# Gated attention: the half-exchanged copy of the base written by two 64-partition activations instead of a second projection

### What does this kernel compute?

```python
norm = jnp.linalg.norm(x, axis=-1, keepdims=True) * D ** (-0.5)
xn = x / jnp.maximum(norm, EPS) * g
uv = jax.nn.silu(xn @ uv_w.T)
u = uv[..., :E]; v = uv[..., E:2 * E]; base = uv[..., 2 * E:]      # E = 256, S = 128
base = base[:, :, None, :] * gamma[None, None] + beta
base = _rope_seq(base)          # [x1*cos - x2*sin, x2*cos + x1*sin], x1 and x2 the halves of S
q = base[:, :, 0]; k = base[:, :, 1]
qk = jnp.einsum('bis,bjs->bij', q, k) + w_rel[idx][None]
kernel = jnp.square(jax.nn.relu(qk / sqrt_s))
out = (u * jnp.einsum('bij,bje->bie', kernel, v)) @ o_w.T
return x * res_scale + out
```

### What does the change do?

The second base projection, its weights `uvs` and their two loads are removed. ScalarE reads the one projection three times: once in whole, and twice for 64 partitions, each time written to the other half of the partitions. One signal follows the last of the three, so the counters per chunk go from 6 to 5, and the projection of u waits for all three reads.

```diff
--- before.py
+++ after.py
@@ -16,6 +16,7 @@
 BATCH, SEQ, D = 8, 512, 128
 T = SEQ // P
 S = 128
+HALF_S = S // 2
 E = 256
 LN_EPS = 1e-5
 NORM_EPS = 1e-5
@@ -150,7 +151,6 @@
         xn = sb("xn", [P, SEQ])
         xnT = sb("xnT", [P, SEQ])
         uvw = sb("uvw", [P, 2 * E + S])
-        uvs = sb("uvs", [P, S])
         ow = sb("ow", [P, 2, D])
         res = sb("res", [P, D])
         gb = sb("gb", [P, 8])
@@ -189,8 +189,8 @@
         skip_added = Signal(sem("skip_added"), 1)
         turned = Signal(sem("turned"), 1)
         xnT_ready = Signal(sem("xnT_ready"), 1)
-        projected = Signal(sem("projected"), 6, 2)
-        proj_read = Signal(sem("proj_read"), 6, 2)
+        projected = Signal(sem("projected"), 5, 1)
+        proj_read = Signal(sem("proj_read"), 5, 1)
         roped = Signal(sem("roped"), 1)
         scored = Signal(sem("scored"), T)
         biased = Signal(sem("biased"), T, 1)
@@ -237,7 +237,7 @@
             own.settle()
             pool.affine_select(out=ident[:], in_=ident[:], compare_op=ALU.not_equal, fill=1.0,
                                base=0, pattern=[[-1, P]], channel_multiplier=1).then_inc(s_ident, 1)
-            pool.wait_ge(s_first, 16 * 4)
+            pool.wait_ge(s_first, 16 * 2)
             own.clear()
 
             def find_scales(n):
@@ -290,8 +290,6 @@
 
             act.dma_start(g_sb[:], g.rearrange("(o a) -> o a", o=1).to_broadcast([P, 1])).then_inc(s_first, 16)
             act.dma_start(uvw[:], uv_t).then_inc(s_first, 16)
-            act.dma_start(uvs[:, 0:64], uv_t[:, 2 * E + 64:2 * E + 128]).then_inc(s_first, 16)
-            act.dma_start(uvs[:, 64:128], uv_t[:, 2 * E:2 * E + 64]).then_inc(s_first, 16)
 
             def load(dst, src):
                 act.dma_start(dst, src).then_inc(s_w, 16)
@@ -309,7 +307,7 @@
             load(res[:], res_scale.rearrange("(o a) -> o a", o=1).to_broadcast([P, D]))
             load(toep[:], w_rel)
 
-            act.wait_ge(s_first, 16 * 4)
+            act.wait_ge(s_first, 16 * 2)
             act.activation(first_silu[:], g_sb[:], ACT.Silu)
 
             def read(n, k, dst, slot):
@@ -320,12 +318,12 @@
 
                 if prev is not None:
                     act.wait_ge(roped.sem, roped.at(prev, 1))
-                    read(prev, 4, base[:, 0], 0)
-                    read(prev, 5, base[:, 1], 1)
+                    act.wait_ge(projected.sem, projected.at(prev, 5))
                 else:
-                    for k in range(2):
-                        act.wait_ge(projected.sem, k + 1)
-                        act.activation(base[:, k], psProj[k][:], ACT.Silu).then_inc(proj_read.sem, 1)
+                    act.wait_ge(projected.sem, 1)
+                act.activation(base[:, 0], psProj[0][:], ACT.Silu)
+                act.activation(base[0:HALF_S, 1], psProj[0][HALF_S:S], ACT.Silu)
+                act.activation(base[HALF_S:S, 1], psProj[0][0:HALF_S], ACT.Silu).then_inc(proj_read.sem, 1)
 
             def copy_T(n):
                 act.wait_ge(turned.sem, turned.at(n, 1))
@@ -388,9 +386,9 @@
 
             def rope(n, prev):
                 if prev is None:
-                    dve.wait_ge(proj_read.sem, 2)
+                    dve.wait_ge(proj_read.sem, 1)
                 else:
-                    dve.wait_ge(proj_read.sem, proj_read.at(prev, 6))
+                    dve.wait_ge(proj_read.sem, proj_read.at(prev, 5))
                 own(dve.tensor_tensor(brot[:, 0], base[:, 0], cosT[:], ALU.mult))
                 own(dve.tensor_tensor(brot[:, 1], base[:, 1], sinT[:], ALU.mult))
                 own.settle()
@@ -463,7 +461,7 @@
         @block.tensor
         def _(pe):
             pe.wait_ge(s_ident, 1)
-            pe.wait_ge(s_first, 16 * 4)
+            pe.wait_ge(s_first, 16 * 2)
 
             def turn(n):
                 pe.wait_ge(xn_ready.sem, xn_ready.at(n, 1))
@@ -476,13 +474,10 @@
                 if prev is not None:
                     pe.wait_ge(proj_read.sem, proj_read.at(prev, 3))
                 pe.matmul(psProj[0][:], uvw[:, 2 * E:2 * E + S], xnT[:], start=True, stop=True).then_inc(projected.sem, 1)
-                if prev is not None:
-                    pe.wait_ge(proj_read.sem, proj_read.at(prev, 4))
-                pe.matmul(psProj[1][:], uvs[:], xnT[:], start=True, stop=True).then_inc(projected.sem, 1)
 
             def body(n, last_step):
+                pe.wait_ge(proj_read.sem, proj_read.at(n, 0))
                 for e in range(2):
-                    pe.wait_ge(proj_read.sem, proj_read.at(n, e - 1))
                     pe.matmul(psProj[e][:], uvw[:, e * P:(e + 1) * P], xnT[:], start=True, stop=True).then_inc(projected.sem, 1)
                 for h in range(2):
                     pe.wait_ge(proj_read.sem, proj_read.at(n, h + 1))
```

### What does the profiler show before the change?

One profiled execution on the slowest core, in us unless ns is written; L12 is line 12 of the kernel. 1 busy time (PEld: TensorE's weight loads), 2 busy tenths in 40 slices (PEclk: granted clock), 3 DMA queues, 4 the chain that ended last, 5 costly groups with the idle time before them and its releaser, 6 DMA issues. The chain is left out here.

```text
span 951.8 us, 17616 instructions
## 1 busy us (share of the span) xinstructions
PE 660.9 (69%) x5816; PEld 489.6 (51%) x5816; DVE 591.4 (62%) x1242; ACT 445.7 (47%) x585; POOL 460.9 (48%) x529
## 2 busy tenths in 40 slices
PE   2588888833592399999077888876239609999930
PEld 1244444413492399998034444443238509999920
DVE  3867767666761176666247998966667406666626
ACT  1333436538482177776043223200648506777714
POOL 5842233024777356667133333331378762666640
PEclk9799999975697599999579999988559858999975
DMA  7910000000211213332200000000013112333209
GB/s 209 229 18 0 0 1 0 1 0 9 81 59 53 69 58 92 90 91 69 70 29 23 23 22 22 0 1 0 1 42 88 52 50 61 95 91 90 85 28 264
DMA packets 70426, 53.99 MB, mean 57 GB/s; under 512 B 9040, under 2 KB 63824, under 8 KB 70096
## 3 DMA queue, kind: packets, MB, share of 16 engines
q1 hardware_dynamic: 54864, 30.34, 12.3%
q0 software_dynamic: 9216, 18.96, 5.9%
q10 hardware_dynamic: 6272, 3.68, 1.3%
HBM read 29.80 MB, written 25.26 MB: 58 GB/s over the span
## 5 line engine op out<-in xcount | busy, mean ns | idle before, releaser
L1416 POOL DMA_INDIRECT yt<-ffn_ys,ffn_xg x160 | 162.3, 1015 | 110.0 <-DVE ffn_ys L1617 84.4
L1456 ACT ACTIVATE ffn_hs<-ffn_psH,scal 128x1024 f32<-128x1024 f32 x112 | 124.7, 1113 | 140.2 <-PE ffn_psH L1696 86.1
L1710 PE MATMUL ffn_psY<-W,ffn_hh 128*128 (+1 forms) x1792 | 169.8, 220 | 3.5 <-DVE ffn_hl L1603 3.5
L1710 PE MATMUL ffn_psY<-W,ffn_hl 128*128 (+1 forms) x896 | 161.9, 220 | 0.0
L1603 DVE SCALAR_TENSOR_TENSOR ffn_hl<-ffn_hs,scal,ffn_hh 128x1024 f16<-128x1024 f32 x112 | 143.8, 1284 | 28.8 <-ACT ffn_hh L1462 27.1
L1398 POOL DMA_INDIRECT xg<-ffn_xs,ffn_slots x128 | 136.9, 1069 | 39.4 <-issue 36.6
L1710 PEld LDWEIGHTS ffn_psY<-W,ffn_hh 128*128 128x128 f16 x1792 | 147.3, 98 | 9.2 <-DVE ffn_hl L1603 2.2
L1462 ACT ACTIVATE ffn_hh<-ffn_hs,scal 128x1024 f16<-128x1024 f32 x112 | 128.6, 1149 | 3.7
L1692 PE MATMUL ffn_psH<-ffn_xT,W 128*128 128x256 f16 x960 | 118.1, 273 | 0.0
L1692 PEld LDWEIGHTS ffn_psH<-ffn_xT,W 128*128 x960 | 88.6, 98 | 10.9 <-issue 0.3
L1710 PEld LDWEIGHTS ffn_psY<-W,ffn_hl 128*128 128x128 f16 x896 | 88.1, 98 | 0.0
(11 more groups left out here) (208 smaller groups left out, 1148.4 us busy)
## 6 DMA issues: line engine op xcount, KB each, us to landing
ffn_xg<-xg SPq DMA_DIRECT2D x80, 129.0 KB
staged_w<-in_exp_w SPq DMA_DIRECT2D x16, 256.0 KB, 5.3
rows<-yt SPq DMA_DIRECT2D x16, 256.0 KB, 3.1
fin_rows<-yt SPq DMA_DIRECT2D x16, 256.0 KB, 4.9
yt<-ffn_ys,ffn_xg POOLq DMA_INDIRECT x160
xg<-filler SPq DMA_DIRECT2D x16, 129.0 KB
X<-in_x SPq DMA_DIRECT2D x8, 256.0 KB, 4.5
xg<-ffn_xs,ffn_slots POOLq DMA_INDIRECT x128, 2.3
```

The source lines that it names most:

```text
L1416: pool.indirect_dma_start(out=yt_d, out_offset=bass.IndirectOffsetOnAxis(ap=xg[:, k % LOADS, t, 2 * D:].bitcast(u32), axis=0), in_=ys[:, k ...
L1456: act.activation(hs[:, i % 2], psH[i % 2][:], ACT.Silu, scale=scal[:, 3:4]).then_inc(silued, 1)
L1710: last = pe.matmul(psY[i % 2][:, t * D:(t + 1) * D], h[:, i % RING, rows], w, start=(c == 0 and k == 0), stop=(c == FC - 1 and k == 2))
```

### What were the times without the change?

| | |
|---|---|
| time, median of 3 runs | 953.43 us (952.66 to 954.12) |
| the profiled execution: own time | 953.54 us |
| the profiled execution: span | 951.8 us |
| TensorE matmuls busy | 660.9 us (69%) |
| VectorE busy | 591.4 us (62%) |
| ScalarE busy | 445.7 us (47%) |
| GpSimd busy | 460.9 us (48%) |

### What was expected?

The end of the last base read, which starts VectorE's rotation, bounds each chunk; about +0.5 us for reads, some 0.6 us gained in the first chunk and a few tenths in the prologue give about -0.5 us: 952.9 us, range 949.8 to 956.2.

### Faster or slower?

About level: a run takes 0.38% more time than it did.

| | before | after |
|---|---|---|
| time, median of 8 runs | 953.48 us (952.66 to 955.82) | 957.45 us (954.69 to 958.61) |
| ratio of the times, after to before | | 1.0038, 95% interval 1.0025 to 1.0052 |
| span of the profiled execution | 951.8 us | 956.5 us |

The changed kernel is slower by 0.38%, some 3.6 us by the ratio (the medians differ by 3.97 us). The two profiled executions took 953.54 and 958.26 us. The first two sections of the page after (the busy time of each engine, and part of the slices) say little of it: TensorE's work is almost as before, and ScalarE has 5 us more.

What follows compares the result with a forecast made beforehand.

Steps and rivals of the forecast that it cites:

- The path: Each gated-attention chunk: VectorE's rotation starts after the last base read, VectorE stays busy until the bias, TensorE waits 3.05 us.
- The price of a read: ScalarE's three base reads: 0.45 us for each behind another, ending after 1.50 us; about +0.5 us in all.
- The lost projection: TensorE, each chunk: the saved projection turns into idle time, since the output projection behind it waits for VectorE's gating anyway.
- The first chunk: First chunk: no 0.94 us wait for the second projection, so three reads end some 0.6 us sooner.
- Two loads less in the prologue: Prologue: removing two loads may give a few tenths of a us more.
- The clock: TensorE's clock: shifted or less even work can add or remove a dip; a 2 us stretch at 0.51 costs about 1 us.
- the strongest way to a loss: Chunks now at full clock: two more dips because TensorE works some 0.86 us less a chunk; about 956 us; slower 0.22.
- The sum: Whole kernel: later reads, first-chunk gain and fewer prologue loads come to about -0.5 us, no change that matters.

### Why was the prediction wrong?

**The main cause.** The forecast was no change that matters (0.5 us less); the kernel became 0.38% slower, 3.6 to 4.0 us. The change moves the end of ScalarE's last read of the base, for which VectorE's rotation waits in every chunk, from 1.46 to 1.80 us after the first read starts (1.40 to 1.81 in the chunks written out), because the two reads of 64 partitions change their start partition and each starts 0.60 us behind the one before instead of 0.48. Over the seven chunks behind the first that is 2.65 of the 3.53 us that the trace shows lost by the end of the gated attention. The proof is what a chunk of the loop takes where the clock does not fall, against the end of the last read, in kernels that differ in the reads, or in a projection of TensorE's that nobody reads:

| kernel | last read ends after the first starts | such a chunk takes | ratio of the times to before |
|---|---|---|---|
| two reads of 128 partitions | 1.09 us | 20.77 us | 0.9926 (0.9901 to 0.9951) |
| before: two projections, two reads | 1.46 us | 21.13 us | |
| three reads of 128 partitions | 1.57 us | 21.26 us | 1.0015 (0.9993 to 1.0037) |
| the changed kernel | 1.80 us | 21.47 us | 1.0038 (1.0025 to 1.0052) |
| the changed kernel, with a second projection that nobody reads | 1.81 us | 21.49 us | 1.0043 (1.0022 to 1.0063) |
| two reads of 128 partitions, then two of 64 that start at partition 0 | 2.04 us | 21.72 us | one run |
| before, its second read split in two | 2.05 us | 21.73 us | 1.0089 (1.0064 to 1.0115) |
| eight reads | 4.34 us | 24.01 us | one run |

Each microsecond by which the last read ends later makes the chunk a microsecond longer.

**The path: right.** The prediction took the end of the last base read as what counts, because VectorE works without a pause from the rotation to the bias and TensorE waits for that. VectorE takes 8.73 us for it before and 8.72 after, and the table shows that the rest of the chunk does not change either.

**The price of a read: the step that failed.** The prediction took 0.45 us for each read behind another, from a row in which two activations in a row took 1.05 us, and expected the three to end after 1.50 us: +0.04 to +0.1 us a chunk, about +0.5 us in all. They ended after 1.80 us, +0.34 to +0.41, and 2.65 us in all. That a read of 64 partitions takes as long as one of 128 was right (0.59 against 0.60 us). But the row was of two instructions with the same partitions, and the half reads of the change have each a different start: 64 to 0, then 0 to 64. With eight reads of chosen ranges the starts stood 0.48 to 0.50 us apart where the start partitions were those of the instruction before, and 0.59 to 0.60 us where they changed. Twice 0.60 in place of twice 0.45 is the 0.3 us that is missing in each chunk.

The Trainium skill bears on this in two places. The Trainium skill's page Perfetto Trace Analysis, section "DVE / Act Engine Instruction (TENSOR_ADD, Activation, etc)", says that a row ends when the writes are acknowledged, and that the next instruction may begin to fetch before that. The traces agree: rows of 0.60 us start 0.48 us apart. The Trainium skill's page Advanced Engine Details and Errata, section "The Read-Write Bubble", says that memory accesses are not pipelined between instructions. By that a second and a third read cost more than their elements. In the traces the whole price of one more read of 512 elements is 0.48 us, or 0.60 with a change of the start; what part of it is the elements, no run here shows.

**The lost projection: right.** TensorE's saved work was expected to turn into waiting. The output projection behind it now waits 0.64 us for VectorE's gating, as the prediction said, and with a projection put back that nobody reads the kernel took 956.62 us, ratio 1.0043 (1.0022 to 1.0063), as slow as without it.

**The first chunk: right in kind, half the size.** Its rotation was to start 0.6 us sooner and started 0.29 us sooner, for the same reason: three reads take 1.81 and not 1.50 us. Two loads less in the prologue were to give a few tenths more and gave nothing: the first read of the base starts at 21.43 us, before at 21.40.

**The clock: part of the loss, and not governed by what the change does to TensorE's load.** The prediction named a slower clock as the strongest way to a loss, for two more falls, because TensorE works less. The trace after has a slow stretch in chunk 0 that ends at 44.1 instead of 43.1 us and a new one at 166 us, together 1.03 us of the 3.53. Among chunks 1 to 4 the clock falls in two, before and after. So the 956 us that the prediction gave for its way to a loss lie near the 957.45 measured by luck: most of the loss is not clock. It also priced a fall at about 1 us, and one in chunks 1 to 4 costs 1.7 (22.82 against 21.13). But the load is not the reason, since putting the projection back did not help and two reads with the same light load made the kernel 0.7% faster. How often the clock falls follows neither the load nor the length of a chunk: among chunks 1 to 4 it fell once with two reads, twice in the kernels before and after, three times with the split read, and not at all with eight reads, whose chunks are the longest. Nor does the length of the wait settle it. The new fall at 166 us stands behind a wait of TensorE's of 2.14 us for ScalarE's reads of u, which was 1.52 us before, but with four reads of the base a wait of 2.23 us in the same place brought none. That it depends on when the waits come is likely, and not shown. So a shift of 0.3 us in a chunk can come back as more or as less, and the total times of single variants are not a straight line where the chunks are.

**The sum.** From the forecast of 0.5 us less to the 3.53 us more at the end of the gated attention it is 4.0 us: 2.2 for the price of a read over seven chunks (2.65 instead of some 0.46), 0.3 for the same in the first chunk, 0.3 for the prologue, 1.0 of clock that the sum did not hold, and 0.1 behind chunk 7.

What remains open: the two profiled executions differ by another 1.2 us behind the gated attention, which no run here assigns to anything. Why a read whose start partition differs waits for the end of the one ahead, no run here shows either.

### What carries over to other kernels?

An operation saved on one engine and given to another is priced by when the waiting engine gets its data, not by busy time: here 0.86 us of TensorE's time a chunk, which was not waited for, was traded for 0.34 us on the path. Price an instruction in a row by the distance of the starts of two of the same form with the same change between them. A pair in the trace that differs in its partitions, its source or its destination can be off by a quarter, which is the whole sum here.

### What did the runs show of the hardware?

- ScalarE, SiLU of 512 fp32 elements a partition from PSUM to SBUF: a row lasts 0.58 to 0.60 us with 64 partitions or 128.
- Two such in a row, with no wait between them, start 0.47 to 0.50 us apart where both read and write from the same start partitions, and 0.59 to 0.61 us apart where a start changes between 0 and 64, which is when the one ahead ends. All eight chunks of each kernel agree. This holds where both sides change, from 0 to 64 and back, and where only the side that is read does (a read from 64 written to 0 behind one from 0 written to 0). Between two PSUM reads a change of the written side alone was not tried. Activations from SBUF, written to 0, followed the reads of chunks 6 and 7 at once: 0.61 to 0.62 us behind a read written to 64, whether it read from 0 or from 64, and 0.48 us behind one read from 64 and written to 0. So the written side alone seems to count as well, and a change of the read side did not where the source also changed from PSUM to SBUF, whose last read before had started at 0.
- A fall of TensorE's clock to half (0.50 to 0.51 in the windows) behind a wait of about 3 us for VectorE costs a chunk 1.7 us: 22.82 against 21.13 us before, 23.17 against 21.47 after, 23.43 against 21.73 with the split read. Not every such wait brings a fall: in the kernel before, one of 3.05 us at 105.94 us brought none. Falls in the last chunks cost less: 0.40 to 0.57 us in chunk 6 of three kernels, and nothing in chunk 5 with eight reads, which took 22.00 us: the 19.05 of before and the 2.94 by which the last read ends later. The Trainium skill, page "TensorE: Matmul & The Clock Gate", section "What's actually happening", says that the clock has two levels, 1.2 and 2.4 GHz, with activity lifting it to the upper. The windows agree, with 0.50 and 1.00 and values between only where a change lies inside a window.
